# Token-by-expert tiles: three of 37 made half as long, and a reordered last group of the first mixer

**Profile.** The page is one execution under the profiler, slowest core; times in us unless marked ns, Lnnn a source line. Parts: engine busy times, 40 slices in busy tenths (PEclk is TensorE's granted clock), DMA queues, the critical chain, the costliest instruction groups (busy, mean ns, idle before and its releaser), DMA issues.

```text
span 2102.4 us, 65544 instructions
## 1 busy us (share of the span) xinstructions
PE 1792.5 (85%) x25858; PEld 1433.2 (68%) x25858; DVE 1574.6 (75%) x5089; ACT 1127.7 (54%) x2201; POOL 1288.6 (61%) x1350
## 2 busy tenths in 40 slices
PE   4877830899999939999999999999999809999997
PEld 2766630677777737887777777777878607777775
DVE  6688761677777657888989898988888737777775
ACT  2434200677777745555555545545544207777775
POOL 3347757378877734545466756556666565776776
PEclk9776665899999969999999999998999559999998
DMA  9310103465555470000000000000000034555553
GB/s 150 90 58 30 33 31 139 134 198 184 183 193 187 141 121 3 3 3 3 4 10 12 11 10 12 9 11 10 12 11 12 16 129 143 189 184 189 184 189 98
DMA packets 95797, 174.94 MB, mean 83 GB/s; under 512 B 53618, under 2 KB 66955, under 8 KB 95492
## 3 DMA queue, kind: packets, MB, share of 16 engines
q10 hardware_dynamic: 21312, 102.00, 14.6%
q1 hardware_dynamic: 56516, 42.48, 8.8%
q0 software_dynamic: 17664, 26.27, 3.7%
HBM read 135.33 MB, written 37.31 MB: 82 GB/s over the span
## 4 chain that ended last, share of the span: by engine, by line
PE 56%; DVE 22%; issue 8%; POOL 6%; ACT 5%; DMA 2%; SPq 0%; DVEq 0%; ACTq 0%; POOLq 0%
PE ps L1069 10%; PE ps L1070 9%; PE ps L1071 9%; PE ps L1150 6%; POOL rows L585 4%; PE ps L1185 3%; PE ps L1199 2%; PE ps L1109 2%; PE ps L1037 2%; ACT rounded L862 2%; PE ps L1081 2%; PE ps L1221 1%; DMA rounded<-weights_by_expert 1%; PE ps L1196 1%; PE ps L1040 1%
## 5 line engine op out<-in xcount | busy, mean ns | idle before, releaser
L1069 PE MATMUL ps<-rounded 97*128 97x512 f32 (+2 forms) x952 | 394.5, 414 | 4.2 <-DVE rounded L1843 2.8
L1070 PE MATMUL ps<-rounded 97*128 97x512 f32 (+2 forms) x952 | 377.2, 396 | 0.0
L1071 PE MATMUL ps<-rounded 97*128 97x512 f32 (+2 forms) x952 | 377.0, 396 | 0.0
L841 ACT ACTIVATE rounded<-ps 128x512 fp32r<-128x512 f32 x444 | 267.3, 602 | 162.1 <-PE ps L1071 157.3
L1150 PE MATMUL ps<-rounded 128*128 128x224 f32 (+1 forms) x2256 | 350.1, 298 | 4.4 <-ACT rounded L862 4.4
L1150 PEld LDWEIGHTS ps<-rounded 128*128 128x128 f32 x2256 | 305.0, 199 | 38.6 <-issue 9.1
L1878 DVE TENSOR_TENSOR rounded<-arena,rounded 128x512 fp32r<-128x512 f32 x296 | 221.8, 750 | 136.2 <-ACT arena L842 135.9
L605 POOL TENSOR_TENSOR rounded<-arena,rounded 128x512 fp32r<-128x512 f32 x148 | 192.5, 1300 | 160.5 <-ACT arena L842 155.7
L842 ACT ACTIVATE arena<-ps 128x512 f32<-128x512 f32 x444 | 267.6, 603 | 0.0
L671 POOL TENSOR_TENSOR w<-arena,consts 128x384 f32<-128x384 f32 x128 | 107.5, 840 | 219.5 <-DVE arena L1361 219.5
L1069 PEld LDWEIGHTS ps<-rounded 97*128 97x128 f32 (+2 forms) x952 | 167.2, 176 | 57.4 <-issue 10.7
(11 more groups left out here) (318 smaller groups left out, 3799.8 us busy)
## 6 DMA issues: line engine op xcount, KB each, us to landing
rounded<-weights_by_expert ACTq DMA_DIRECT2D x148, 673.0 KB, 4.5
arena<-rows SPq DMA_DIRECT2D x74, 208.0 KB, 2.6
residual<-in_x SPq DMA_DIRECT2D x16, 384.0 KB, 7.3
weights_by_expert<-rounded SPq DMA_DIRECT2D x8, 672.0 KB, 3.8
residual<-after_ffn SPq DMA_DIRECT2D x12, 384.0 KB, 6.8
after_ffn<-arena POOLq DMA_INDIRECT x148
out<-arena POOLq DMA_INDIRECT x148
w<-in_w SPq DMA_DIRECT2D x4, 576.0 KB
```

The costliest lines, as they stand in the source:

```text
L841: act.activation(hidr[:, 0, c, :], bank(UPS[step % len(UPS)]), ACT.Gelu)
L1069: pe.matmul(dst, left[0], right[0], start=start, stop=False)
L1070: pe.matmul(dst, left[1], right[0], start=False, stop=False)
L1071: return pe.matmul(dst, left[0], right[1], start=False, stop=stop)
```

**Old kernel.**

| | before |
|---|---|
| time, median of 3 runs | 2111.3 us (2108.26 to 2111.42) |
| the profiled execution, its own time | 2104.41 us |
| its span, first to last instruction | 2102.4 us |
| mean granted clock of TensorE | 0.894 |
| busy: PE / PEld / DVE / ACT / POOL | 1792.5 / 1433.2 / 1574.6 / 1127.7 / 1288.6 us |
| indirect DMAs of the first routing (L585) | 128, 1028 ns each |
| indirect DMAs behind the experts (L596) | 148 in each layer, 1100 and 1055 ns each |

**Task.**

```python
scores = jnp.einsum('bsd,de->bse', x, gate_w) + gate_b
probs = jax.nn.softmax(scores, axis=-1)
topk_vals, topk_idx = jax.lax.top_k(probs, TOP_K)
mask = jnp.sum(jax.nn.one_hot(topk_idx, NUM_EXPERTS, dtype=probs.dtype), axis=-2)
masked = probs * mask
masked = masked / (jnp.sum(masked, axis=-1, keepdims=True) + 1e-09)
h = jax.nn.gelu(jnp.einsum('bsd,edh->ebsh', x, w1) + b1[:, None, None, :], approximate=False)
y = jnp.einsum('ebsh,ehd->ebsd', h, w2) + b2[:, None, None, :]
out = jnp.einsum('bse,ebsd->bsd', masked, y)
```

**Modification.** Each experts' layer now has 34 tiles of 512 tokens and, after them, three tiles of 256. A pair of experts whose last tile holds at most 256 tokens may end in a short tile; the plan gets 13 more operations on VectorE that find these pairs. All operations of a short tile work on half the columns, it has two row scatters in place of four, and it loads the same weights.

In the first mixer ScalarE computes the exponential of the rows ahead of all copies of mixed columns. For the last group alone, the gates and places of the third group move ahead of the mixing: `gated` behind the second `peaks`, `placed` behind the second `below_peaks`, their exponential and TensorE's ranks accordingly. `kept_std` of the next group moves from behind `below_peaks` to behind the sixth `add_rows`, and GpSimd issues 18 scatters of the third group, not 16, ahead of the last group's powers.

```diff
-TILES = (TOK + NPAIR * (T512 - 1)) // T512
+HALVES = 3
+FULL = 34
+TILES = FULL + HALVES
 REGION = TOK + T512
-FILL = TILES - TOK // T512
+FILL = 5
...
+        def blocks(t):
+            return Q if t < FULL else Q // 2
+
+        def width(t):
+            return blocks(t) * P
+
+        def scattered(l, t):
+
+            mine = range(t % XRING, TILES, XRING)
+            return 16 * (l * sum(blocks(x) for x in mine) + sum(blocks(x) for x in mine if x <= t))
...
-                def scatter(t, blocks):
+                def scatter(t, some):
                     if not 0 <= t < TILES:
                         return
                     pool.wait_ge(f["comb"], l * 2 * TILES + 2 * t + 2)
-                    for i in blocks:
+                    for i in some:
+                        if i >= blocks(t):
+                            continue
...
-                        pool.tensor_tensor(hidr[:, 1, c, :], hid[:, step % HIDS, :], hidr[:, 0, c, :].bitcast(F32), ALU.subtract).then_inc(f["low_pool"], 1)
+                        pool.tensor_tensor(hidr[:, 1, c, 0:width(t)], hid[:, step % HIDS, 0:width(t)], hidr[:, 0, c, 0:width(t)].bitcast(F32), ALU.subtract).then_inc(f["low_pool"], 1)
                     if c in ON_POOL:
                         scatter(t - 2, range(0, 2) if c == ON_POOL[0] else range(2, Q))
...
-                cut = (22, 22, 16, SIDE)[g]
+                cut = (22, 22, 18, SIDE)[g]
                 scatter_group(g, range(cut))
...
                 softmax_exp(g, 0)
-                mixed_columns(g, 0)
-                mixed_columns(g, 1)
+                if g == G - 1:
+                    gate_exp(g - 1)
                 softmax_exp(g, 1)
-                for q in range(2, NQ):
+                for q in range(NQ):
                     mixed_columns(g, q)
                 if g + 1 < G:
                     normalise(g + 1, range(20 if g else SIDE))
-                if g:
-                    gate_exp(g - 1)
+                    if g:
+                        gate_exp(g - 1)
...
-                        act.activation(hidr[:, 0, c, :], bank(UPS[step % len(UPS)]), ACT.Gelu)
-                        act.activation(hid[:, step % HIDS, :], bank(UPS[step % len(UPS)]), ACT.Gelu).then_inc(f["gelu"], 1)
+                        act.activation(hidr[:, 0, c, 0:width(t)], bank(UPS[step % len(UPS)])[:, 0:width(t)], ACT.Gelu)
...
             for g in range(G):
+                if g == G - 1:
+                    ranks_of(g - 1)
                 for q in range(NQ):
                     mix_columns(g, q)
                 for q in range(NQ):
                     mix_rows(g, q)
-                    if q == 3 and g:
+                    if q == 3 and 0 < g < G - 1:
                         ranks_of(g - 1)
...
-                    for i in range(Q):
+                    for i in range(blocks(t)):
                         ins = pe.transpose(bank(4)[0:D, i * P:(i + 1) * P], xnt[:, t % 2, i, :], ident)
...
-                    product(bank(UPS[step % len(UPS)]), halves(w[:, :, n * P:(n + 1) * P]), halves(xtr[0:D + 1, :, t % 2, :])).then_inc(f["up"], 1)
+                    product(bank(UPS[step % len(UPS)])[:, 0:width(t)], halves(w[:, :, n * P:(n + 1) * P]), halves(xtr[0:D + 1, :, t % 2, 0:width(t)])).then_inc(f["up"], 1)
...
-                    product(bank(2 + e)[0:D, :], halves(w[:, :, n, :]), halves(hidr[:, :, c, :]), n == 0, n == CPE - 1).then_inc(f["down"], 1)
+                    product(bank(2 + e)[0:D, 0:width(t)], halves(w[:, :, n, :]), halves(hidr[:, :, c, 0:width(t)]), n == 0, n == CPE - 1).then_inc(f["down"], 1)
...
                                           rc["k512"].unsqueeze(1).to_broadcast([P, NPAIR, SIDE + 1]), ALU.is_gt))
+                for n, name in enumerate(("pair_a", "pair_b")):
+                    ch.done(dve.tensor_copy(of_pair[:, n + 1, :], rc[name]))
                 ch.link(dve.tensor_reduce(n_tiles, over[:, :, :], AX.X, ALU.add))
+                ch.link(dve.scalar_tensor_tensor(short_by, n_tiles, -float(T512), count_f, ALU.mult, ALU.add))
+                ch.link(dve.tensor_scalar(short, short_by, -float(T512 // 2), None, ALU.is_le))
+                ch.link(dve.tensor_tensor_scan(short_no, rc["ones"], short, 0.0, ALU.mult, ALU.add))
+                ch.done(dve.tensor_tensor(of_half[:, :, :], short_no.unsqueeze(1).to_broadcast([P, HALVES, NPAIR]), rc["half_no"].unsqueeze(2).to_broadcast([P, HALVES, NPAIR]), ALU.is_equal))
+                ch.link(dve.scalar_tensor_tensor(short_by, short_no, float(HALVES), short, ALU.is_le, ALU.mult))
+                ch.link(dve.tensor_tensor(n_tiles, n_tiles, short_by, ALU.subtract))
+                ch.done(dve.tensor_tensor(of_half[:, :, :], of_half[:, :, :], short.unsqueeze(1).to_broadcast([P, HALVES, NPAIR]), ALU.mult))
+                ch.link(dve.scalar_tensor_tensor(of_pair[:, 0, :], n_tiles, float(T512), rc["origin_spare"], ALU.mult, ALU.add))
+                ch.link(dve.tensor_tensor(half_parts[:, :, :, :], of_pair.unsqueeze(2).to_broadcast([P, 3, HALVES, NPAIR]), of_half.unsqueeze(1).to_broadcast([P, 3, HALVES, NPAIR]), ALU.mult))
+                ch.link(dve.tensor_reduce(plan_f[:, :, FULL:TILES], half_parts[:, :, :, :], AX.X, ALU.add))
+                ch.done(dve.tensor_scalar(plan_f[:, 0, FULL:TILES], plan_f[:, 0, FULL:TILES], float(SPARE), None, ALU.add))
...
                 below_peaks(g, 0)
                 peaks(g, 1)
+                if g == G - 1:
+                    gated(g - 1)
                 shares(g, 0)
                 below_peaks(g, 1)
-                if g + 1 < G:
-                    kept_std(g + 1)
+                if g == G - 1:
+                    placed(g - 1)
                 shares(g, 1)
                 turn_columns(g)
                 add_rows(g, range(2))
-                if g:
+                if 0 < g < G - 1:
                     gated(g - 1)
                 add_rows(g, range(2, 4))
-                if g:
+                if 0 < g < G - 1:
                     placed(g - 1)
                 add_rows(g, range(4, 6))
+                if g + 1 < G:
+                    kept_std(g + 1)
                 add_columns(g, 6)
...
                     n = l * 2 * TILES + 2 * t + e
                     dve.wait_ge(f["yt_pe"], n + 1)
                     need(dve, f["comb"], n)
-                    for i in range(Q):
+                    for i in range(blocks(t)):
```

More of the change, by code:

```diff
@@ L46 @@
 NOWHERE = 1 << 20
+SPARE = NPAIR * REGION + (FILL - 1) * T512
 CPT = 2 * CPE
@@ L56 @@
 UNITS = G * SIDE // UNIT
-for n, w in (("onward", P), ("every", P), ("reset", NPAIR * SIDE), ("reset_unit", NPAIR * UNIT), ("k512", SIDE + 1), ("j", TILES), ("j512", TILES), ("step_a", NPAIR), ("step_b", NPAIR),
+for n, w in (("onward", P), ("every", P), ("reset", NPAIR * SIDE), ("reset_unit", NPAIR * UNIT), ("k512", SIDE + 1), ("j", FULL), ("j512", FULL), ("half_no", HALVES), ("origin_spare", NPAIR), ("pair_a", NPAIR), ("pair_b", NPAIR), ("step_a", NPAIR), ("step_b", NPAIR),
              ("origin", NPAIR), ("ones", NPAIR)):
@@ L226, in metaformer @@
         count_f = part(NPAIR)
-        past = part(TILES, NPAIR)
-        picked_ = part(TILES, NPAIR)
+        past = part(FULL, NPAIR)
+        picked_ = part(FULL, NPAIR)
         jump = part(NPAIR)
+        short_by = part(NPAIR)
+        short = part(NPAIR)
+        short_no = part(NPAIR)
+        of_half = part(HALVES, NPAIR)
+        of_pair = part(3, NPAIR)
+        half_parts = part(3, HALVES, NPAIR)
         plan_f = part(3, TILES)
@@ L499, in tokens @@
                     if t >= XRING:
-                        sp_.wait_ge(y_out[t % XRING], 16 * Q * uses(l, t - XRING, XRING))
+                        sp_.wait_ge(y_out[t % XRING], scattered(l, t - XRING))
                     n = sp_.value_load(plan[0:1, 0, t:t + 1], min_val=0, max_val=NPAIR * REGION + (FILL - 1) * T512)
-                    sp_.dma_start(xs[:, t % XRING, :, :], rows[bass.ds(n, T512), :].rearrange("(p q) n -> p q n", q=Q)).then_inc(x_ld[t % XRING], 16)
+                    sp_.dma_start(xs[:, t % XRING, 0:blocks(t), :], rows[bass.ds(n, width(t)), :].rearrange("(p q) n -> p q n", q=blocks(t))).then_inc(x_ld[t % XRING], 16)
                 tokens(0)
@@ L512, in expert_tiles @@
                 for n in range(XRING):
-                    sp_.wait_ge(y_out[n], 16 * Q * uses(l, max(range(n, TILES, XRING)), XRING))
+                    sp_.wait_ge(y_out[n], scattered(l, TILES - 1 - (TILES - 1 - n) % XRING))
             def mixer_weights():
@@ L655, in _ @@
             for n in range(XRING):
-                pool.wait_ge(y_out[n], 16 * Q * uses(0, max(range(n, TILES, XRING)), XRING))
+                pool.wait_ge(y_out[n], scattered(0, TILES - 1 - (TILES - 1 - n) % XRING))
             edges = rounded[:, :, 0:PARTS[2]].rearrange("p s (a w) -> p s a w", w=SIDE).bitcast(F32)
@@ L801, in columns @@
                         act.wait_ge(f["up"], l * LAST + CPT * (t - 1))
```

(27 more changed lines are left out.)

**Predicted.** It took TensorE to set the pace in the experts' layers, a long tile every 9.50 us. 33 us from the experts and 12 us from the first mixer gave 45 us: 2066 us, between 2050 and 2082.

**Effect.** The kernel now needs 1.1% less time.

The changed kernel takes 2087.94 us (median of 7 runs, 2077.76 to 2095.72) against 2111.42 us of the kernel before beside it (7 runs, 2108.26 to 2117.8): a ratio of 0.9885, interval 0.9854 to 0.9915. It is faster, by about half of what was forecast. The profiled execution took 2077.76 us.

The account below looks back on a forecast made before the run.

Parts of the forecast that it names:

- 33 from the experts: Both experts' layers: 13.5 us from three short tiles, less 3, plus 6 at the tail, twice: 33 us.
- Three half tiles save 10.5 us in each layer: Experts' layers: three short tiles give 13.5 us per layer, less 3 us for GpSimd's older scatters and late weights.
- a short tile from 5 us: Experts' layers, TensorE: a short tile takes about 5 us against 9.50 us for a long one, weight loads still hidden.
- The tail of scatters gives 6 us in each layer: End of each experts' layer: four scatters stay of ten, 1.28 us apart, behind the last subtraction; 6 us gained per layer.
- 12 us in the first mixer: First mixer: two waits go, 4 us counted from VectorE's and 8 us from GpSimd's, 12 us together.
- The first wait: First mixer, third group: VectorE's 6.38 us idle for GpSimd's statistics goes with later `kept_std`; 4 us counted, columns' mixing then limits.
- the wait for the last powers: First mixer: 8 us counted of GpSimd's 16.36 us idle, because the scatters then wait for the last group's powers.
- Thirteen operations more in the plan: Plan in both layers: the 13 more operations hide behind scatters.
- Late gates, late weights and a lasting tail: Slower side: gates delay the last mixing, late weights stall each short tile some 5 us, tail stays; 2116 us, chance 0.02.

Follow-up runs that it names:

- light weights: Changed kernel with short tiles loading only the last two columns of each expert's weights, so their outputs differ: 2086.85 us, ratio 0.9887 to the kernel before.

**Why the gain was half of the forecast.**

The main cause of the measured outcome is the short tiles: with them alone the kernel took 2085.01 us, 0.9894 of the time before (0.9873 to 0.9915), the whole change 0.9885. The new order of the first mixer, alone, took 0.998 (0.9957 to 1.0003) and gives nothing that can be told from zero. The forecast was 45 us, 33 from the experts and 12 from the mixer; the direction was right, 21 us of the sum were not there, and the time fell outside the range. By the two traces, 10.6 us are missing in the mixer, 7 at the end of the first experts' layer and 3 in the two layers.

- *Three half tiles save 10.5 us in each layer* (13.5 less 3 for late weights and for GpSimd's older scatters). Nearly right. From the first input transposes to the last combine the layers got 8.7 and 9.2 us shorter (361.1 to 352.4, and 358.7 to 349.5); in the six traces with short tiles they took 351.3 to 356.1 and 348.6 to 351.7 us. A 256-column pass starts 0.12 us after the last one with its weight load hidden, as estimated. What keeps a short tile from 5 us is, as far as the runs show, GpSimd: while short tiles run, it still scatters the long tiles before them, at 3.2 us for two scatters and a subtraction. Late weights alone were not it: with hardly any weights to load TensorE's 7.2 us of waits for them became 6.1 us of waits for GpSimd and 1.1 for weights, and the short tiles took 0.1 us less in the first layer and 1.2 in the second. No run took the scatters away.
- *The tail of scatters gives 6 us in each layer, since both end alike.* Right for the second: 14.0 us from the last combine to the end became 8.0. This step failed for the first layer. The next stage there does not wait for the scatters. VectorE needs 17 to 19 us, behind the last combine, to prepare the second mixer's weights, and was back-to-back busy before the change (18.6 us from the last combine to the first row sums) and after it (19.7). The tail's 6 us were never on the path. With 5.4 us of this preparation moved into the layer the stretch fell to 13.0 us. This work stood in the trace of the kernel before, and the prediction counted only GpSimd's scatters there.
- *12 us in the first mixer*: 4 for the wait that the later `kept_std` removes, 8 for the scatters of the third group that start earlier. This step failed as a sum: the first experts started 1.4 us earlier. The first wait went, and was worth the 4 us: VectorE finished the third group's softmax of the rows 4.4 us earlier. TensorE's row mixing of that group ended 8 us earlier (215.9 in place of 223.9 us), because its last steps also ran at the higher of the two levels of TensorE's clock (1.9 us a step and not 3.4). But the gates moved ahead of the last mixing need the third group's powers, which stand behind 22 scatters of the second group on GpSimd, and VectorE idled 7.51 us for them. Then 7 us of gates and 3 us of places came ahead of the last group's row mixing and not beside it. VectorE had nothing left to do while TensorE mixed, and waited 14.0 us for it; six of the eight steps ran at the lower level of the clock, 3.4 us each, while in the kernel before the last three took 1.9 us each. So the row sums came at 302.0 us in place of 291.5. From the steps' durations I estimate that the clock has about 6 us of this; no run parts it from the order of the gates. GpSimd needs these row sums for the last powers, which stand in its order ahead of 46 scatters; it idled 17.31 us there in place of 16.36 us at the places. Two runs show what this order costs. With the gates put back the first experts started at 365.8 us and not 371.7. With the gates ahead, but only 14 scatters in front of the third group's powers, they started at 365.7. I had named the wait for the last powers, and charged it at 8 us of the 16; it took nearly all of them.
- *Thirteen operations more in the plan are hidden behind scatters.* In the first mixer this holds: the plan follows the places, some 40 us ahead of the last scatter. It holds in the second layer too: there the plan ended 14 us ahead of the last scatter (1697.6 and 1711.6 us).
- *Late gates, late weights and a lasting tail could make it slower, 2116 us.* Each of the three was there in part, and together they cost gains, not time.

**What to carry to other kernels.**

A wait that goes away pays only up to the next thing in the same engine's order: list what each later instruction of that queue needs, and when it now comes, before crediting the wait. When a stage's tail gets shorter, look at every engine that has to finish before the next stage starts; the longest one may be busy with something else. In a tile that is made smaller, work that belongs to older tiles keeps its size, and the engine that carries it can set the new pace. Work that is moved out from beside another engine's work leaves that engine's pace exposed, here TensorE's at its lower clock.

**What the runs showed of the hardware.**

TensorE's granted clock has two levels in these traces, 0.50 (1.2 GHz) and 1.00 (2.4 GHz). In the last group of the changed kernel six steps of the row mixing ran at the lower level, with TensorE busy throughout (280 to 290 us of the changed kernel; columns: length, then busy time of PE, PEld, DVE, ACT, POOL, granted clock, share of DMA, GB/s):

```profile
280.00:290.00 10.00, 10.00 (x120) 8.59 (x116) 3.05 (x4) 0.00 (x0) 3.83 (x4) 0.50 0.09 28
```

A step there takes 3.4 us; at the higher level in the third group the same instructions take 1.9 us (TensorE's timeline of the changed kernel, one step of each):

```profile
213.90 1.14 PE L1059 MATMUL ps<-arena,early 97*128 97x100 f32 x8
214.97 0.92 PE L1062 MATMUL ps<-arena 32*32 32x100 f32 x32
...
277.58 2.03 PE L1059 MATMUL ps<-arena,early 97*128 97x100 f32 x8
279.54 1.56 PE L1062 MATMUL ps<-arena 32*32 32x100 f32 x32
```

In the kernel before the last group ended at the higher level (its last step, same view):

```profile
281.48 1.14 PE L1037 MATMUL ps<-arena,early 97*128 97x100 f32 x8
282.54 0.92 PE L1040 MATMUL ps<-arena 32*32 32x100 f32 x32
```

In the last group this followed the order of the instructions. In all five traces with the gates ahead, the last six steps stayed at the lower level, some 20 us of it. In all three with the gates behind (the kernel before, the short tiles alone, the gates put back) TensorE's four passes for the ranks (128x192) stand between the fourth step and the fifth, and the clock rose behind them. Whether these passes are the reason is not shown: in the second and third groups they stand at the same place in every kernel, and there the clock stayed low in 5 of 16 cases.

In those groups the level differed between executions whose instructions up to there are the same. The second group's row mixing took 23.6 us in the changed kernel, and 29.4 us both with the preparation moved and with light weights; the third group's took 23.8, 23.6 and 29.3 us. The first experts of these three executions start at 371.7, 379.5 and 378.3 us, with the mixer's order alone at 373.4; with the old order they start at 373.1 and 373.9. So single executions of the new order lie between 2 us ahead of the old and 6 us behind it, and cannot tell what the order is worth; the ten runs of the order alone tell it better, 1.75 us below the kernel before with an interval that includes no change. The Trainium skill, in "TensorE: Matmul & The Clock Gate" (Part 1), says that the number of matmuls that a kernel runs at the lower clock while it warms up varies from run to run; these executions differ in the same way in the middle of a kernel.

GpSimd's subtraction of half the columns costs more than half: 0.74 us for 256 and 1.30 for 512, or 2.2 ns an element and some 0.18 us besides. The Trainium skill gives about 2.6 cycles an element for a tensor_tensor in "GPSIMD Engine Reference" (3.1 Elementwise) and 1.2 GHz for the engine (1. Specifications); worked out from these figures, an element is estimated at 2.2 ns, and the trace agrees.
